# Decoder block on one core: second attention's weight products by head, a new passage to the feed-forward, and one router pass for sixteen sequences

## The diff under test

- Weight products: an item of B's preparation was one tile of 128 rows of the joined heads (four tiles of two segments of 64 columns, two of four segments of 32), together with the W_qr x W_kr rows of that tile. Now items 0 to 3 are one head each, 192 columns at a time, and items 4 and 5 hold three tiles each of the W_qr x W_kr rows. ScalarE and VectorE put a head's result in place with two instructions each; the W_qr x W_kr results are copied by VectorE, formerly by ScalarE.
- Passage: the gate and up products of C's first unit are issued in the drain of B, around the output product of its second step. The turn of normalized chunk 1 moves from sequence 12 to 14, that of chunk 2 to behind unit 1 of C and that of chunk 3 to behind unit 3, in the banks of the router. The high and low parts of C's weights and the low parts of the normalized chunks are reordered on ScalarE, VectorE and GpSimd.
- Router: `gw` is widened from 16 to 32 columns (the rest zero) and is the stationary operand; the logits come expert-major, 512 tokens at a time, each chunk on its own 32 rows of the output, are copied out by ScalarE and transposed back. The gate runs once over 16 sequences instead of twice over 8. The transposes of the routing weights are in one place behind unit 8 instead of behind 7 and 11, and the load of C's next weights comes behind the first spread of routing weights instead of ahead of their store.

```diff
@@ -330,6 +331,21 @@
                 return [(h, late + 64, 32, 32 * i) for i, h in enumerate((0, 3, 1, 2))]
             return [(h, late, 64, 64 * i) for i, h in enumerate((0, 1) if t < 2 else (3, 2))]
 
+        def b_rows(h):
+
+            first = 0 if h < 2 else 2
+            return first, 64 * (h % 2 if h < 2 else 3 - h), 32 * (0, 3, 1, 2).index(h)
+
+        def b_split(ap, h):
+
+            first, wide, narrow = b_rows(h)
+            return [ap[:, first:first + 2, :, wide:wide + 64], ap[:, 4:6, :, narrow:narrow + 32]]
+
+        def b_columns(bk):
+
+            by_part = bk[:, 0:KT * XQ].rearrange("p (k j a) -> p j k a", k=KT, j=2)
+            return [by_part[:, :, :, 0:64], by_part[:, :, :, 64:XQ // 2]]
+
         def b_table(t):
 
             return t % 2 + 2 * (t >= 4)
...
@@ -409,8 +425,7 @@
 
 
         B_EXTRA = {("final", 12, 0): [("ln", 8, 0, 2), ("ln", 8, 1, 3)],
-                   ("final", 12, 1): [("ln", 9, 0, 7), ("ln", 9, 1, 2)],
-                   ("drain", 0, 2): [("ln", 10, 0, 2), ("ln", 10, 1, 3)]}
+                   ("final", 14, 2): [("ln", 9, 0, 7), ("ln", 9, 1, 3)]}
 
 
         @block.sync
...
@@ -492,10 +508,10 @@
             for g in range(CG):
                 for c in range(NC):
                     if g == 0:
-                        if c == 0:
-                            load_raw(1)
                         store_comb(c)
                     spread(g, c)
+                    if g == 0 and c == 0:
+                        load_raw(1)
                     if g and c == 0 and g < CG - 1:
                         load_raw(g + 1)
             for c in range(NC):
...
@@ -669,16 +685,18 @@
             def b_prep(g_to, t, bk):
 
                 pe.wait_ge(b_raw_s, g_to * 16 + 16)
-                for kt in range(KT):
-                    for h, a, w, row in b_segments(t):
-                        pe.matmul(bk[:, 128 * kt + row:128 * kt + row + w],
-                                  raw_b[:, RB_WQ + h * DM + 128 * kt:RB_WQ + h * DM + 128 * (kt + 1)],
-                                  raw_b[:, RB_KCQ + h * XQ + a:RB_KCQ + h * XQ + a + w], start=True, stop=True)
-                for h, a, w, row in b_segments(t):
-                    p, i = h // 2, h % 2
-                    at = RB_QR + 2 * p * 2 * XQ + XQ * i + a
-                    last = pe.matmul(bk[row:row + w, 256:384], raw_b[:, at:at + w],
-                                     raw_b[:, RB_KR + 128 * p:RB_KR + 128 * (p + 1)], start=True, stop=True)
+                if t < HG:
+                    for kt in range(KT):
+                        last = pe.matmul(bk[:, XQ * kt:XQ * (kt + 1)],
+                                         raw_b[:, RB_WQ + t * DM + 128 * kt:RB_WQ + t * DM + 128 * (kt + 1)],
+                                         raw_b[:, RB_KCQ + t * XQ:RB_KCQ + (t + 1) * XQ], start=True, stop=True)
+                    return last
+                for k in range(XT // 2):
+                    for h, a, w, row in b_segments(XT // 2 * (t - HG) + k):
...
@@ -727,9 +745,10 @@
             place = [0]
 
             def prep_of(g_to, t):
+                head = 1 if t < 2 else HG - 1
                 if isinstance(g_to, int) and g_to == 0:
-                    return t
-                slots = [k for k in B_PLACE if k[2] == ("prep", t)]
+                    return head
+                slots = [k for k in B_PLACE if k[2] == ("prep", head)]
                 return (g_to - 1) * BN + (BF + B_PLACE[slots[0]])
 
             def b_unit(g, u, first=False, final=False, drain=False):
@@ -738,14 +757,11 @@
                 def slot(s):
                     for what in B_EXTRA.get((a_part(first, final, drain), u, s), []):
                         if what[0] == "ln":
-                            if what[1:3] == (9, 1):
-                                pe.wait_ge(ln_h, 2 * 8 + 1)
                             if what[1] == 8:
                                 pe.wait_ge(b_if, BF + (NG - 1) * BN + len(B_PLACES[True]))
                             if what[1:3] == (9, 0):
                                 pe.wait_ge(b_qs, NG * NC)
-                            if drain:
-                                pe.wait_ge(ln_h, 2 * 9 + 2)
+                                pe.wait_ge(ln_h, 2 * 8 + 2)
                             ln_turn(*what[1:])
                     if drain:
                         return
@@ -788,6 +804,8 @@
                     w = (u - 2) % UN
                     pe.wait_ge(b_pt, n - 1)
                     wait(pe, b_ol, n - 2)
+                    if drain and u == 1:
+                        c_gate(0, 0, 0, 0)
                     for i in range(2):
                         last = pe.matmul(ps[64 * i:64 * i + 64, OB, 0:XP * S], kvr[:, w, 0, :],
                                          pt[:, u % 2, XP * i:XP * (i + 1), :], start=True, stop=True)
@@ -802,25 +820,53 @@
                             last = pe.matmul(ps[:, YB, 0:DM], o_[:, (u - 3) % 2, p, :], w_[:, p, :],
                                              start=p == 0 and i == 0, stop=p == XP - 1 and i == 2)
                     last.then_inc(b_wo, 1)
+                if drain and u == 1:
+                    c_up(0, 0, 0, 0)
                 slot(2)
 
 
-            def c_logits(p, bk):
+            def c_gate(g, k, c, t):
+
+                v = g * (NC * TG) + k
+                if c == 0:
+                    pe.wait_ge(c_lo, g * TG + (t + 1))
+                if isinstance(g, int) and g == 0 and t == 0:
+                    ln_ready(2 * NC + c)
+                wait(pe, c_sg, v - 1)
+                three_pass(bank(C_G[k % 2]), lambda kt: wch[:, t, 128 * kt:128 * (kt + 1)],
+                           lambda kt: wcl[:, t, 128 * kt:128 * (kt + 1)], c).then_inc(c_g, 1)
+
+            def c_up(g, k, c, t):
+
+                v = g * (NC * TG) + k
+                wait(pe, c_h, v - 1)
+                three_pass(bank(C_U[k % 2]), lambda kt: wch[:, t, 256 + 128 * kt:384 + 128 * kt],
+                           lambda kt: wcl[:, t, 256 + 128 * kt:384 + 128 * kt], c).then_inc(c_u, 1)
+
+            def c_logits():
 
                 pe.wait_ge(c_gws, 16)
-                pe.wait_ge(ln_f, (2 * NC + (p + 1) * NC // GP) * KT)
-                for i in range(GB):
-                    b = GB * p + i
-                    for kt in range(KT):
-                        last = pe.matmul(ps[:, bk, E * i:E * (i + 1)], xnf[:, kt, S * b:S * (b + 1)], gw[:, kt, :],
-                                         start=kt == 0, stop=kt == KT - 1)
+                pe.wait_ge(ln_h, 3 * NC * KT)
+                for kt in range(KT):
+                    for c in range(NC):
+                        last = pe.matmul(ps[EQ * c:EQ * (c + 1), C_X[0], :], gw[:, kt, :], xnf[:, kt, CW * c:CW * (c + 1)],
+                                         start=kt == 0, stop=kt == KT - 1, skip_group_check=True)
                 last.then_inc(c_lg, 1)
 
-            def c_turn(r, bk):
-
-                pe.wait_ge(c_gs, GP * GATE_STEPS if r >= NC // GP else GATE_STEPS + 1)
-                pe.matmul(ps[0:CB * E, bk, 0:S], gp[:, CB * r:CB * (r + 1), :], idf[:, :],
-                          start=True, stop=True).then_inc(c_ct, 1)
+            def c_token_major():
+
+                pe.wait_ge(c_lt, 1)
+                for j in range(CB):
+                    last = pe.transpose(quads(bank(C_X[1]))[:, j, :], glt[:, S * j:S * (j + 1)], idf[:, :])
+                last.then_inc(c_lm, 1)
+
+            def c_turn():
+
+                pe.wait_ge(c_gs, GATE_STEPS)
+                for r in range(NC):
+                    last = pe.matmul(ps[0:CB * E, C_X[0], S * r:S * (r + 1)], gp[:, CB * r:CB * (r + 1), :], idf[:, :],
+                                     start=True, stop=True)
+                last.then_inc(c_ct, 1)
 
 
             pe.wait_ge(s_const, 16)
...
@@ -866,8 +912,6 @@
                 b_unit(NG, u, drain=True)
 
 
-            pe.wait_ge(b_y, NG * UN)
-
             def c_down(v, par, g, c, t):
 
                 pe.wait_ge(c_l, v + 1)
@@ -884,27 +928,25 @@
 
             def c_unit(g, k, c, t, before):
                 v = g * (NC * TG) + k
-                if c == 0:
-                    pe.wait_ge(c_lo, g * TG + (t + 1))
                 first = isinstance(g, int) and g == 0
-                if first and t == 0:
-                    ln_ready(2 * NC + c)
-                wait(pe, c_sg, v - 1)
-                three_pass(bank(C_G[k % 2]), lambda kt: wch[:, t, 128 * kt:128 * (kt + 1)],
-                           lambda kt: wcl[:, t, 128 * kt:128 * (kt + 1)], c).then_inc(c_g, 1)
-                wait(pe, c_h, v - 1)
-                three_pass(bank(C_U[k % 2]), lambda kt: wch[:, t, 256 + 128 * kt:384 + 128 * kt],
-                           lambda kt: wcl[:, t, 256 + 128 * kt:384 + 128 * kt], c).then_inc(c_u, 1)
-                if first and k == 0:
+                if not (first and k == 0):
+                    c_gate(g, k, c, t)
+                    c_up(g, k, c, t)
+                if first and k == 1:
```

(119 more changed lines are left out.)

## The computation

```python
x = x + attn(layernorm(x))                  # differential attention, 16 heads, window 64
x = x + xattn(layernorm(x), ctx)            # second attention
x = x + ffn(layernorm(x))
# second attention: DIM_Q, H, K, D_C, D_CQ, R = 256, 16, 128, 64, 192, 64
q_hk = (hidden_q @ Wq.T).reshape(B, S, H, K)
q_big = rope(einsum('bshk,hkq->bshq', q_hk, w_kc_q))
q_r = einsum('bshq,hqr->bhsr', q_big, W_qr)
k_r = einsum('bld,hdr->bhlr', kv_r, W_kr)
attn = softmax(einsum('bhsr,bhlr->bhsl', q_r, k_r))
# feed-forward: H, I, E, TOP_K = 256, 176, 16, 6; shared part of 352
shared_out = silu_and_mul(xf @ shared_w1.T) @ shared_w2.T
probs = softmax(xf @ gate_w.T)
routing_weights, selected = top_k(probs, 6)        # not renormalized
moe_out = sum over experts of combine * (silu_and_mul(xf @ w1[e].T) @ w2[e].T)
```

## Baseline

| | before |
|---|---|
| median of 3 runs | 1394.78 us (1394.64 to 1397.84) |
| the profiled execution's own time | 1395.27 us |
| its span | 1393.4 us |
| TensorE busy (share of the span) | 1309.9 us (94%) |
| VectorE, ScalarE, GpSimd busy | 847.0 us (61%), 722.3 us (52%), 470.7 us (34%) |
| the chain that ended last, by engine | PE 71%, issue 12%, DVE 6%, ACT 4%, POOL 4%, DMA 2% |
| mean granted TensorE clock | 0.978 of full speed |

### One profiled run, no edit

One profiled execution on the slowest core, in us unless ns is written; L12 is line 12 of the kernel. 1 busy time (PEld: TensorE's weight loads), 2 busy tenths in 40 slices (PEclk: granted clock), 3 DMA queues, 4 the chain that ended last, 5 costly groups with the idle time before them and its releaser, 6 DMA issues.

```text
span 1393.4 us, 27992 instructions
## 1 busy us (share of the span) xinstructions
PE 1309.9 (94%) x9948; PEld 1026.1 (74%) x9948; DVE 847.0 (61%) x1985; ACT 722.3 (52%) x2767; POOL 470.7 (34%) x466
## 2 busy tenths in 40 slices
PE   5899999999999888999999999959999999999998
PEld 3677887887887765666676666548888888888887
DVE  7788788787887576646646656755443343333433
ACT  2788887887887554444444444453333242333322
POOL 3222122212211134534534534550044253432532
PEclk9899999999999899999999999988999999999999
DMA  6011002000102101001002001010134234253130
GB/s 213 16 32 39 17 17 54 17 16 16 32 16 88 34 1 73 1 2 73 2 1 72 1 1 59 1 40 18 33 70 132 63 93 90 38 132 75 43 100 30
DMA packets 29684, 64.57 MB, mean 46 GB/s; under 512 B 6784, under 2 KB 12032, under 8 KB 28288
## 3 DMA queue, kind: packets, MB, share of 16 engines
q1 hardware_dynamic: 29568, 63.05, 16.3%
HBM read 52.42 MB, written 2.23 MB: 39 GB/s over the span
## 4 chain that ended last, share of the span: by engine, by line
PE 71%; issue 12%; DVE 6%; ACT 4%; POOL 4%; DMA 2%; SPq 1%; POOLq 0%; DVEq 0%; ACTq 0%
PE ps L515 30%; PE ps L879 9%; PE ps L698 4%; PE ps L802 4%; PE ps L631 4%; PE ps L663 3%; PE ps L792 3%; PE ps L776 3%; PE ps L784 2%; PE ps L674 2%; POOL ea L1622 2%; PE ps L654 2%; DMA cw<-comb_d 2%; ACT ea L1392 1%; PE ps L570 1%
## 5 line engine op out<-in xcount | busy, mean ns | idle before, releaser
L1751 POOL TENSOR_TENSOR sg<-sg,cw 128x512 f32<-128x512 f32 x88 | 113.6, 1291 | 278.6 <-ACT sg L1558 270.6
L1333 DVE TENSOR_TENSOR hh<-ps,sg 128x512 f32<-128x512 f32 x100 | 69.2, 692 | 182.1 <-POOL sg L1751 165.6
L1359 ACT ACTIVATE hhh<-hh 128x512 fp32r<-128x512 f32 x100 | 63.2, 632 | 209.0 <-DVE hh L1333 198.2
L1359 ACT ACTIVATE pt<-ps 128x512 f32<-128x512 f32 x128 | 76.8, 600 | 179.3 <-PE ps L784 112.9
L1392 ACT ACTIVATE ea<-ps,negmax 128x64 f32<-128x64 f32 (+1 forms) x512 | 164.6, 341 | 6.0 <-DVE negmax L1085 6.0
L515 PE MATMUL ps<-xnh,wch 128*128 128x512 f32 x400 | 159.6, 399 | 0.5 <-DVE x_sb L1046 0.5
L515 PE MATMUL ps<-xnh,wcl 128*128 128x512 f32 x400 | 159.3, 398 | 0.0
L515 PE MATMUL ps<-xnl,wch 128*128 128x512 f32 x400 | 158.5, 396 | 0.0
L1132 DVE TENSOR_TENSOR qcs<-ps,tabb 128x512 f32<-128x512 f32 x192 | 123.5, 686 | 54.6 <-PE ps L515 54.2
L1622 POOL TENSOR_TENSOR ea<-ea,rden 128x128 f32<-128x128 f32 (+1 forms) x128 | 62.2, 507 | 230.8 <-DVE rden L1041 230.8
L1629 POOL TENSOR_TENSOR eb<-eb,rsum 128x512 f32<-128x512 f32 x64 | 66.5, 1039 | 172.7 <-DVE rsum L1172 172.7
(11 more groups left out here) (149 smaller groups left out, 3436.6 us busy)
## 6 DMA issues: line engine op xcount, KB each, us to landing
raw_w<-in_rawb_dram SPq DMA_DIRECT2D x4, 2432.0 KB, 9.4
kva<-ktmp SPq DMA_DIRECT2D x64, 128.0 KB, 2.3
cw<-comb_d SPq DMA_DIRECT2D x32, 256.0 KB, 4.8
raw_w<-in_rawc_dram SPq DMA_DIRECT2D x4, 1920.0 KB, 8.1
cw<-comb_d SPq DMA_DIRECT2D x16, 224.0 KB, 4.2
raw_a<-in_wqk_dram SPq DMA_DIRECT2D x4, 768.0 KB, 4.5
cw<-comb_d SPq DMA_DIRECT2D x16, 192.0 KB, 5.9
cw<-comb_d SPq DMA_DIRECT2D x16, 160.0 KB, 5.5
```

The source lines that it names most:

```text
L1333: dve.tensor_tensor(hh[:, par, :], bank(C_U[par]), sg[:, par, :], ALU.mult).then_inc(c_h, 1)
L1359: return act.activation(dst, src, ACT.Copy)
L1751: pool.tensor_tensor(sg[:, par, :], sg[:, par, :], cw[:, c % 2, t, :], ALU.mult).then_inc(c_hs, 1)
```

## A guess before measuring

TensorE was taken to bound the kernel, running dry only at the passage to the feed-forward. Weight products 15 + passage 12 + router 4.7 - 1.7 = 30 us, less some slippage: 1366 us, range 1355 to 1379.

## Measured

Run time went down by 2.6%.

The changed kernel takes 1360.99 us (median of 4 runs, 1358.82 to 1362.26) against 1395.66 us before (1394.64 to 1397.84, 4 runs): a ratio of 0.9744, 95% interval 0.9728 to 0.976, about 35 us faster.

A forecast was written before the change was run, and what follows sets the result against it.

The forecast's parts named there:

- Weight products: Second attention's groups and the first attention's tail: 192-column records by head save 3.9 us in three groups, 3 us once: 15 us.
- Passage: Attention to feed-forward: first unit's products fill the drain, normalizations move; 8 of 15.9 us idle stay, 4 us clock return: 12 us.
- the clock's term: Passage to the feed-forward, 900 to 960 us: low clock costs 7 us, of which 4 should come back.
- The reason given for the passage: First feed-forward unit's gate and up products fill the drain; the last two normalizations are taken between units; 12 us in all.
- Router: Logits: two stretches of 3.6 us become 1.9 us plus at most 0.6 us of transposes: 4.7 us less, 1.7 us back.
- what is given back: Router: one gate pass of sixteen sequences may make VectorE late for the down products, costing 1.7 us.
- The strongest other way: First feed-forward units: crowded VectorE, slowed beside GpSimd, stalls TensorE at half clock; late weight load delays tiles: 1400 us; slower given 0.03.

## Afterwards

### Why the prediction was right

The forecast was 30 us, 1366 us, in a range of 1355 to 1379 us; the kernel takes 1360.99 us, 35 us less than before. The main cause of the outcome is two terms of about the same size. One is the weight products by head, with which alone the kernel took 1381.1 us instead of 1396.65 us. The other is the stretch from the last sequences of the second attention to the twelfth unit of the feed-forward, called the passage, with the router in it: it took 91.8 us instead of 107.6 us. The terms, one by one:

- **Weight products, forecast 15 us: right.** The reasoning was that 16 records of 192 columns at 0.18 us each replace 64 records at 0.11 to 0.13 us each, which had only 64 or 32 columns. In the trace four of the wide records take 0.74 us from start to start of what follows, 0.185 us each. Forecast were 3.9 us for each of three groups and 4.1 to 4.2 us measured (28.49 to 24.3 us), and 3 us for the first group in the first attention's tail, where the trace of the changed kernel shows 3.6 us (73.71 to 70.13 us) and that with the weight products alone 2.9 us. The longer copies and the use of two banks in turn were charged 1 us a group; one wait of 0.41 us is what shows.
- **Passage, forecast 12 us: the idle time as forecast, the clock's term too small.** Idle time was to fall by 8 us, and 4 of 7 us of lost clock were to come back. Over passage and router together TensorE's idle time fell by 3.9 us, from 15.3 to 11.4 us; 4.05 us of what stays is a new wait for the router's gate, and without it the fall is 7.9 us. Busy time fell by 12.0 us. The router's shorter records are 4.8 us of that, less 0.1 us for the turn of the routing weights (two stretches of 0.65 us before, 1.40 us after); the remaining 7.3 us are mainly matmuls that no longer run at half clock. Before, the clock was at 0.50 from 932 to 951 us (11.7 us busy) and at 0.61 from 916 to 920 us, which cost an estimated 7.4 us (half of 11.7 us and 0.39 of 4 us). All of it came back, not 4 us of it: after the change the same work runs at 1.00. The fall to 0.59 behind the second stretch of logits (975 to 979 us), which the forecast didn't count, is gone as well, an estimated 1.6 us, but a fall to 0.79 behind the new wait (962 to 970 us) costs as much.
- **The reason given for the passage was the smaller one.** The first unit's gate and up products in the drain were put first. Put back behind the drain, they made the passage 3.5 us longer. With the third chunk's normalization turn (TensorE's transposes of that chunk) put back into the drain it was 9.7 us longer, with 6 us more idle time and the clock at 0.92. Before the change TensorE waited 6.16 us there for VectorE's normalization, and everything behind it in TensorE's order waited too, including work that was ready: the softmax weights of the last sequence were done at 930.2 us and their transposes ran at 938.1 us. Moving that turn behind ready work is the larger part of what made the passage shorter, and without it filling the drain brings nothing: with both put back the passage is 9.1 us longer, no more than with the turn alone.
- **Router, forecast 3 us net (4.7 us saved, 1.7 us given back): the step that failed is what is given back.** The saving was sized right: 7.28 us of logits became 1.92 + 0.60 us. Sixteen columns of weights against 512 moving columns is the swap that the Trainium skill names "Stationary-Streaming Swap + Column Tiling" (TensorEngine Tiling (Array Packing), section When to Use Tiling), and the trace agrees that four column strips run together: 16 records of 512 columns in 1.92 us. Given back was more: TensorE reached the turn of the routing weights at 958.3 us, the last nine operations of VectorE's gate over sixteen sequences ran from 958.24 to 962.34 us, and TensorE waited 4.05 us for them where 1.7 us had been allowed. The wait was its place in the order: with the turn one unit later it was gone and the passage 4.6 us shorter. What made up for it was not forecast: with the old router in the new passage the clock fell to 0.53 and 0.76 for 7 us each around the narrow logits, and the passage was 4.5 us longer. So the net came out above the 3 us forecast although the wait was more than twice its allowance; that part is luck. By this experiment 11.3 of the 15.8 us are left for the passage without the router, against 12 us forecast.
- **Left out of the sum.** The loop of the feed-forward behind unit 12 became 2.6 us shorter. The three kernels with the narrow router weights (before, weight products alone, old router) take 42.41 us for ten units, the five with the widened ones 42.24 to 42.25 us, about 1.5 us over the whole loop. Whether the shifted addresses do it or something else of the router's rebuild wasn't tried. Up to the last group of the first attention, whose code is untouched, the changed kernel's trace was 2.3 us longer than that of before; the stretch from the first scores to that mark varied between 426.95 and 430.62 us over the eight kernels.

The strongest other way forecast, at 1400 us, was VectorE crowded enough to stall TensorE at half clock. Such a stall exists, but it is one wait of 4 us with the clock at 0.79 for the 8 us after it.

### What to carry to other kernels

Look at what stands first in the order of an in-order engine at a stage's end: an instruction whose input is late blocks ready work behind it, and its price is the wait, the waits that follow from it and the half clock behind them: here 9.7 us in all, with 3.4 us for the wait itself. Look also at what runs beside the operation that is waited for: the same normalization took VectorE 1.4 to 5.6 us, by how much of GpSimd's work ran beside it. Filling a gap with ready work pays only if that work stands ahead of the late instruction. When two halves of a chain of small operations are merged into one pass, count how much later its last result comes and place its consumer by that: one unit later was worth 4.6 us in the passage, until the next consumer, here the load of the routing weights, became the late one.

### What the runs showed of the hardware

**The clock fell behind stretches in which TensorE was never idle.** In the kernel before, TensorE was busy through both windows and from 951 us on, and the clock still dropped behind the second stretch of 16-column logits (971.29 to 974.9 us):

```profile
971.00:975.00 4.00, 4.00 (x35) 3.91 (x35) 3.03 (x10) 0.63 (x1) 0.00 (x0) 0.98 0.00 0
975.00:979.00 4.00, 4.00 (x18) 3.67 (x18) 0.53 (x1) 0.00 (x0) 0.00 (x0) 0.59 0.00 0
```

The granted clock has two levels, and 0.59 means that most of these 4 us ran at 1.2 GHz instead of 2.4 GHz. It came back after products of 256 and 512 columns. Three kernels have two stretches of these logits each, and the clock fell at four of the six: at the second of the kernel before, at the second of the one with the weight products alone (0.57 from 960 to 964 us), and at both with the old router in the new passage (0.53 and 0.76 over 7 us). It stayed at 1.00 behind the first stretch of the first two of these kernels (959.26 to 962.9 us before), and behind the 512-column logits of the kernel after. What decides between them isn't shown. The Trainium skill says that the gate is set by "how busy the PE has been recently" (TensorE: Matmul & The Clock Gate, section What's actually happening). The trace agrees where the engine was idle: in the kernel before, the clock fell within the 6.16 us of idle time and was 0.50 from 932 to 951 us. Where it was not idle, the busy time of the records doesn't foretell the clock, and the measured clock decides.

**VectorE's normalization is two to four times longer beside GpSimd.** Its four instructions over one chunk, in three kernels, with the GpSimd instructions that ran beside them. In the kernel after, first while GpSimd computes low parts, then without it:

```profile
913.95 4.44 DVE L991 TENSOR_SCALAR xnt<-x_sb,mv,rstd 128x256 f32<-128x256 f32 x4
...
924.52 1.38 DVE L991 TENSOR_SCALAR xnt<-x_sb,mv,rstd 128x256 f32<-128x256 f32 x4
```

```profile
913.93 3.67 POOL L1708 TENSOR_TENSOR wcl<-raw_w,wch 128x768 fp32r<-128x768 f32 x2
```

In the kernel before, beside three such GpSimd instructions; for these four TensorE waited 6.16 us:

```profile
930.57 5.63 DVE L949 TENSOR_SCALAR xnt<-x_sb,mv,rstd 128x256 f32<-128x256 f32 x4
```

```profile
930.20 5.53 POOL L1665 TENSOR_TENSOR wcl<-raw_w,wch 128x768 fp32r<-128x768 f32 x3
```

In the kernel with the third chunk's turn back in the drain, beside one:

```profile
913.92 2.92 DVE L995 TENSOR_SCALAR xnt<-x_sb,mv,rstd 128x256 f32<-128x256 f32 x4
```

```profile
914.20 1.85 POOL L1712 TENSOR_TENSOR wcl<-raw_w,wch 128x768 fp32r<-128x768 f32 x1
```

So none, one, two and three of them beside it go with 1.38, 2.92, 4.44 and 5.63 us. GpSimd's own instruction keeps its 1.8 to 1.9 us throughout. The Trainium skill lists GpSimd's SBUF interfaces as "Shared with VectorE" and names the kinds of VectorE instructions that contend (GPSIMD Engine Reference, section 1. Specifications). The four lengths agree that the two contend; which of these kinds the normalization is, no run shows.
